# Expert tiles: row numbers copied ahead of the take, input weights issued ahead of output weights

### Which function is being tuned?

```python
# layer 0: 16 experts, hidden 512
h1 = jnp.einsum('bsd,edh->bseh', x, w1)
h2 = jnp.einsum('bsd,edh->bseh', x, w2)
hidden = silu(h1) * h2
expert_out = jnp.einsum('bseh,eho->bseo', hidden, w3)
y = jnp.einsum('bseo,bse->bso', expert_out, dispatch)     # two experts per node
# layer 1: 8 experts, hidden 512
h = gelu(xf @ w1 + bb1)          # per expert
y = h @ w2 + bb2
out = acc + we[:, None] * y
```

### What does the change do?

VectorE's `mark` (the note copy) moves ahead of the take of the tile before. It no longer waits for the scatter that last used the buffer, but for the take that last read the note. The take first waits for that scatter and copies the home numbers to a new tile `aim`, from which GpSimd scatters. SyncE's loop is rewritten: the input weights of tile i are issued ahead of the output weights of tile i-1, and the expert number and the fresh flag are read for each of the two.

```diff
@@ -1267,7 +1267,7 @@
         wi = [sb(f"wi{n}", [P, 2, 2, hidden]) for n in range(nw)]
         wo = sb("wo", [P, 2, HB, D])
         xin, xT, out, sums = sb("xin", [P, 2, WIDE]), sb("xT", [P, 2, D]), sb("out", [P, 2, D]), sb("sums", [P, 2, D])
-        note = sb("note", [P, 2, 2])
+        note, aim = sb("note", [P, 2, 2]), sb("aim", [P, 2])
         gate, hid = sb("gate", [P, 2, hidden]), sb("hid", [P, 2, hidden])
         if b_in is not None:
             bias_in, bias_out = sb("bias_in", [P, 2, HB]), sb("bias_out", [P, 2, D])
@@ -1277,8 +1277,8 @@
         more = 1 if b_in is not None else 0
         loaded_x, loaded_out = ([s(f"{name}_loaded_{w}{k}") for k in range(2)] for w in ("x", "out"))
         loaded_in = [[s(f"{name}_loaded_in{n}{k}") for k in range(2)] for n in range(nw)]
-        turned_s, copied, hidden_s, gated, ready, made, taken, noted, weighed = (
-            s(f"{name}_{n}") for n in ("turned", "copied", "hidden", "gated", "ready", "made", "taken", "noted", "weighed"))
+        turned_s, copied, hidden_s, gated, ready, made, taken, noted, weighed, aimed = (
+            s(f"{name}_{n}") for n in ("turned", "copied", "hidden", "gated", "ready", "made", "taken", "noted", "weighed", "aimed"))
         sent_home = [s(f"{name}_sent_home{k}") for k in range(2)]
         block = x.enter_context(nc.Block())
 
@@ -1300,38 +1300,49 @@
 
         @block.sync
         def _(sp):
-            pairs = sp.value_load(g.route.pairs[0:1, 1:2], min_val=FEWEST + 1, max_val=tiles // 2)
-            with sp.Fori(0, pairs) as j:
-                for k in range(2):
-                    i = 2 * j + k
-                    e = sp.value_load(g.route.expert[0:1, bass.ds(i, 1)], min_val=0, max_val=w_out.shape[0] - 1)
-
-                    fresh = sp.value_load(g.route.fresh[0:1, bass.ds(i, 1)], min_val=0, max_val=1)
-                    one = lambda a: a[bass.ds(e, 1)]
-                    sp.wait_ge(hidden_s, done(i) - 2)
+            def whose(i):
+                e = sp.value_load(g.route.expert[0:1, bass.ds(i, 1)], min_val=0, max_val=w_out.shape[0] - 1)
+                return (lambda a: a[bass.ds(e, 1)]), sp.value_load(g.route.fresh[0:1, bass.ds(i, 1)], min_val=0, max_val=1)
+
+            def load_in(i, k):
+                one, fresh = whose(i)
+                sp.wait_ge(hidden_s, done(i) - 2)
+                settle(sp, c)
+                if more:
+                    sp.wait_ge(ready, done(i) - 2)
                     settle(sp, c)
+                with sp.If(fresh > 0):
+                    for n in range(nw):
+                        sp.dma_start(wi[n][:, k], one(w_in[n]).rearrange("o (b p) f -> p (o b) f", p=P)).then_inc(loaded_in[n][k], 16)
                     if more:
-                        sp.wait_ge(ready, done(i) - 2)
-                        settle(sp, c)
-                    with sp.If(fresh > 0):
-                        for n in range(nw):
-                            sp.dma_start(wi[n][:, k], one(w_in[n]).rearrange("o (b p) f -> p (o b) f", p=P)).then_inc(loaded_in[n][k], 16)
-                        if more:
-                            with nc.allow_non_contiguous_dma(reason="one value per hidden column"):
-                                sp.dma_start(bias_in[:, k, :], one(b_in).rearrange("o (b p) -> p (o b)", p=P)).then_inc(loaded_in[0][k], 16)
-                    with sp.If(fresh < 1):
-                        for n in range(nw):
-                            sp.sem_inc(loaded_in[n][k], 16 * (1 + more))
-                    sp.wait_ge(made, done(i) - 2)
+                        with nc.allow_non_contiguous_dma(reason="one value per hidden column"):
+                            sp.dma_start(bias_in[:, k, :], one(b_in).rearrange("o (b p) -> p (o b)", p=P)).then_inc(loaded_in[0][k], 16)
+                with sp.If(fresh < 1):
+                    for n in range(nw):
+                        sp.sem_inc(loaded_in[n][k], 16 * (1 + more))
+
+            def load_out(i, k):
+                one, fresh = whose(i)
+                sp.wait_ge(made, done(i) - 2)
+                if more:
+                    sp.wait_ge(taken, done(i) - 2)
+                settle(sp, c)
+                with sp.If(fresh > 0):
+                    sp.dma_start(wo[:, k], one(w_out).rearrange("o (b p) f -> p (o b) f", p=P)).then_inc(loaded_out[k], 16)
                     if more:
-                        sp.wait_ge(taken, done(i) - 2)
-                    settle(sp, c)
-                    with sp.If(fresh > 0):
-                        sp.dma_start(wo[:, k], one(w_out).rearrange("o (b p) f -> p (o b) f", p=P)).then_inc(loaded_out[k], 16)
-                        if more:
-                            sp.dma_start(bias_out[:, k, :], one(b_out).to_broadcast([P, D])).then_inc(loaded_out[k], 16)
-                    with sp.If(fresh < 1):
-                        sp.sem_inc(loaded_out[k], 16 * (1 + more))
+                        sp.dma_start(bias_out[:, k, :], one(b_out).to_broadcast([P, D])).then_inc(loaded_out[k], 16)
+                with sp.If(fresh < 1):
+                    sp.sem_inc(loaded_out[k], 16 * (1 + more))
+
+            def step(i, k, n, first=False, last=False):
+                load_in(i, k)
+                if not first:
+                    load_out(i - 1, 1 - k)
+                if last:
+                    load_out(i, k)
+
+            steps(sp, step)
+            settle(sp, c)
 
         @block.gpsimd
         def _(pool):
@@ -1340,8 +1351,9 @@
 
             def step(i, k, n, first=False, last=False):
                 pool.wait_ge(taken, done(i))
+                pool.wait_ge(aimed, i + 1)
                 settle(pool, c)
-                nc.gpsimd.indirect_dma_start(home, bass.IndirectOffsetOnAxis(ap=note[:, k, 0:1].bitcast(I32), axis=0),
+                nc.gpsimd.indirect_dma_start(home, bass.IndirectOffsetOnAxis(ap=aim[:, k:k + 1].bitcast(I32), axis=0),
                                              out[:, k, :], None).then_inc(sent_home[k], 16)
 
             n = steps(pool, step)
@@ -1446,12 +1458,14 @@
 
             def mark(i, k, n):
                 ve.wait_ge(loaded_x[k], (n + 1) * 16)
-                ve.wait_ge(sent_home[k], (n + 1) * 16)
+                ve.wait_ge(taken, done(i) - 2)
                 nc.vector.tensor_copy(note[:, k, :], xin[:, k, D:WIDE]).then_inc(noted, 1)
 
             def take(i, k, n):
                 ve.wait_ge(made, done(i))
                 ve.wait_ge(noted, i + 1)
+                ve.wait_ge(sent_home[k], (n + 1) * 16)
+                nc.vector.tensor_copy(aim[:, k:k + 1], note[:, k, 0:1]).then_inc(aimed, 1)
                 got = ps_o[k][:, 0:D]
                 if more:
                     nc.vector.tensor_tensor(sums[:, k, :], got, bias_out[:, k, :], ALU.add).then_inc(weighed, 1)
@@ -1464,9 +1478,9 @@
                     ve.wait_ge(gated, i + 1)
                     ve.wait_ge(made, done(i) - 2)
                     nc.vector.tensor_tensor(hid[:, k, :], gate[:, k, :], ps_h[1][k][:], ALU.mult).then_inc(ready, 1)
+                mark(i, k, n)
                 if not first:
                     take(i - 1, 1 - k, before(k, n))
-                mark(i, k, n)
                 if last:
                     take(i, k, n)
 
```

### Where does the old version spend its time?

The page is one execution under the profiler, slowest core; times in us unless marked ns, Lnnn a source line. Parts: engine busy times, 40 slices in busy tenths (PEclk is TensorE's granted clock), DMA queues, the critical chain, the costliest instruction groups (busy, mean ns, idle before and its releaser), DMA issues. The chain is left out here.

```text
span 4900.8 us, 60313 instructions
## 1 busy us (share of the span) xinstructions
PE 2769.4 (57%) x12606; PEld 2337.1 (48%) x12606; DVE 2172.2 (44%) x8513; ACT 1074.9 (22%) x3843; POOL 2449.6 (50%) x2496
## 2 busy tenths in 40 slices
PE   0037677744799996443995445553525555541663
PEld 0013577742799996222884333433313333321553
DVE  4124544443444444450213357677456766641112
ACT  0000011100222221010110134344314444410221
POOL 2421677774666666204111277677447777704113
PEclk9569555556555555556998566565556677755997
DMA  7110333342332233103354032232223333402433
GB/s 183 9 55 20 80 100 100 99 102 58 80 83 79 79 84 90 35 2 114 122 173 155 21 56 53 43 56 52 42 61 98 97 96 97 93 1 87 111 93 122
DMA packets 251583, 389.78 MB, mean 80 GB/s; under 512 B 94521, under 2 KB 167064, under 8 KB 251414
## 3 DMA queue, kind: packets, MB, share of 16 engines
q0 software_dynamic: 106192, 275.13, 22.1%
q1 hardware_dynamic: 90298, 74.98, 5.3%
q10 hardware_dynamic: 54924, 38.11, 3.3%
HBM read 327.89 MB, written 60.12 MB: 79 GB/s over the span
## 5 line engine op out<-in xcount | busy, mean ns | idle before, releaser
L818 POOL DMA_INDIRECT sage_rows<-table_y,sage_idx x960 | 977.6, 1018 | 428.2 <-issue 284.2
L2007 PE MATMUL g_ps<-g_scaled,ident 128*128 128x132 f32 (+1 forms) x1920 | 610.4, 488 | 696.2 <-ACT g_scaled L1993 695.0
L2007 PEld LDWEIGHTS g_ps<-g_scaled,ident 128*128 128x128 f32 x1920 | 452.5, 289 | 868.5 <-ACT g_scaled L1993 599.9
L1917 POOL DMA_INDIRECT g_rows<-table_g,g_idx x480 | 524.3, 1092 | 184.9 <-issue 145.6
L1917 POOL DMA_INDIRECT g_rows<-table_l,g_idx x480 | 479.0, 998 | 199.4 <-issue 139.9
L1993 ACT ACTIVATE g_scaled<-g_rows,g_weight 128x66 f32<-128x66 f32 (+1 forms) x1920 | 535.3, 361 | 0.8 <-PE g_ps L2007 0.7
L927 PE MATMUL kf_m<-v,kf_feat 128*128 (+2 forms) x2000 | 404.3, 382 | 121.2 <-DVE kf_feat L890 121.2
L927 PEld LDWEIGHTS kf_m<-v,kf_feat 128*128 128x128 f32 (+1 forms) x2000 | 392.7, 311 | 134.2 <-issue 127.9
L1001 PEld LDWEIGHTS qf_y<-mix,qf_featT 128*128 128x128 f32 (+1 forms) x2000 | 448.2, 333 | 0.0
L1001 PE MATMUL qf_y<-mix,qf_featT 128*128 128x33 f32 (+1 forms) x2000 | 435.2, 390 | 0.0
L1344 POOL DMA_INDIRECT home<-e_out,e_note x112 | 107.6, 961 | 591.1 <-DVE e_out L1460 573.4
(11 more groups left out here) (464 smaller groups left out, 3566.6 us busy)
## 6 DMA issues: line engine op xcount, KB each, us to landing
e_wi<-in_L_ffn_w_dram SPq DMA_DIRECT2D x52, 512.0 KB, 4.2
sage_rows<-table_y,sage_idx POOLq DMA_INDIRECT x960, 2.8
e_xin<-sorted ACTq DMA_DIRECT2D x116, 129.0 KB, 2.1
e_wo<-in_L_ffn_w_dram SPq DMA_DIRECT2D x26, 512.0 KB, 4.0
e_wi<-in_L_ffn_W_dram SPq DMA_DIRECT2D x17, 512.0 KB
e_wo<-in_L_ffn_W_dram SPq DMA_DIRECT2D x17, 512.0 KB, 4.4
sorted<-clear_zero ACTq DMA_DIRECT2D x1, 8448.0 KB, 43.0
g_rows<-table_l,g_idx POOLq DMA_INDIRECT x480
```

What stands on the lines that cost most here:

```text
L818: nc.gpsimd.indirect_dma_start(rows_[:, q % SAGE_RING, u, :], None, table, bass.IndirectOffsetOnAxis(ap=idx[:, q // 4, k:k + 1], axis=0)). ...
L1917: nc.gpsimd.indirect_dma_start(rows_[:, q, u, :], None, table, bass.IndirectOffsetOnAxis(ap=idx[:, q // 4, k:k + 1], axis=0)).then_inc(gat ...
L2007: last = nc.tensor.matmul(ps[k % BANKS][:, 0:W], c.ident[:], scaled[:, k % 2, u, :], start=(u == 0), stop=(u == GROUP - 1))
```

### What were the times without the change?

| what | value |
|---|---|
| time, median of 3 runs | 4898.59 us (4886.5 to 4899.97) |
| the profiled execution: its own time / span | 4902.67 us / 4900.8 us |
| granted TensorE clock, mean | 0.65 |
| layer 0 experts, first to last scatter's input | 2301.1 to 2644.0 us, 58 tiles |
| layer 1 experts, first to last scatter's input | 4523.4 to 4839.1 us, 54 tiles |
| one tile's output matmuls (`give`), both layers | 1.89 us |
| layer 1: SyncE's issue of an output bias (0.38 us) and of the next input weight | at 4651.29 and 4654.10 us |
| layer 1: the same tile's note copy on VectorE | 4657.32 us, 0.16 us long |

### What was predicted before the run?

The prediction took TensorE's transfer waits, chiefly the row load's loop in the second expert stage, as the bound. Savings of 58 + 11 + 8 + 4 = 81 us, less some 8, gave 73 us: 4825 us, between 4798 and 4868.

### Faster or slower?

Change in run time: -2.3%.

| what | before | with the change |
|---|---|---|
| time, median | 4899.28 us (4886.5 to 4901.16) | 4787.35 us (4776.16 to 4789.75) |
| ratio to before | | 0.9772 (0.975 to 0.9795) |
| the profiled execution: its own time / span | 4902.67 / 4900.8 us | 4776.16 / 4774.4 us |
| layer 0 experts, first to last output multiplication | 342.9 us | 318.7 us |
| between the two expert stages, code untouched | 1879.4 us | 1859.5 us |

The kernel is 112 us faster, well beyond the forecast of 74 us. The two expert stages give 24.2 + 83.0 = 107 us. The stretch between them holds the same code and took 1859.5 to 1879.4 us in the six profiled executions of this study, and the profiled execution above is the shortest of them there by luck (20 us); the medians carry about 5 us from outside the experts.

The account below looks back on a forecast made before the run.

Parts of the forecast that it names:

- The main cause: Second expert stage: row loads wait for the note, copied after the previous tile's take; 77.9 us of TensorE waits over 51 tiles.
- the sum: Both expert stages: savings of 58 + 11 + 8 + 4 = 81 us, less some 8, giving 73 us.
- 69 us forecast: Second expert stage: 58 us gained from row waits and 11 us from input weights issued ahead of output weights.
- 58 was forecast: Second expert stage: of 77.9 us of row wait some 20 us stay, so 58 us are gained.
- 11 + 4 us: Input weights issued ahead of output weights: 11 us back in the second expert stage, 4 us in the first.
- Keeping 20 us of the row wait: Second expert stage: overlapping loads on fresh-weight tiles and ScalarE's activation before the copy leave some 20 us of row wait.
- The floor: Second expert stage: TensorE's own work, 2.05 + 0.44 and 1.89 us, is 4.38 us a tile against about 5.9 now.
- 12 us was forecast: First expert stage: 8 us back of 12.6 us of row waits, 4 us of 10.3 us of weight waits.
- The deduction of 8 us: Both expert stages: the same bytes come in less time, so some 8 us come off the 81 us.
- SyncE's second pair of register loads, the way to a slower kernel: SyncE's weight issues could need 6.3 us a tile, 0.4 over today's pace, on 112 tiles: 4943 us; slower 0.06.

### Why the prediction had the cause and missed the size

**The main cause was named rightly.** In layer 1's experts every tile waited for its rows, because their load was issued only behind the take of an output, and that take stood behind the output matmuls that follow the transpose of the rows before. TensorE waited 77.9 us at 51 transposes before and 3.1 us at 2 after the change. With the note moved ahead of the take and the weights' order left as it was, the kernel took 4826.64 us against 4897.33 us: 71 of the 112 us, and layer 1's experts fell from 315.7 to 249.8 us. On top of the new weights' order the earlier note is worth more still, 4917.05 - 4787.35 = 130 us.

**What failed is the sum.** It gave each named wait a saving of its own and took TensorE's own work as fixed. TensorE's busy time fell by 12.7 us in layer 1 and 5.4 us in layer 0, 18 us in all, for which the sum had no term; that is the largest part of the 38 us by which the forecast fell short. Idle time beyond the forecast makes about 8 us (2 us in layer 1, 6 us in layer 0), the 8 us taken off for transfers in less time did not show, and some 5 us lie outside the experts, where the same code took between 1859.5 and 1879.4 us from one execution to the next. That layer 1's idle time came out near the forecast (71 us gone, 69 us forecast) is luck: the rows gave 74.8 us where 58 was forecast, the weights and biases gave nothing where 11 was.

**The weights' order was sized as a small gain of its own, 11 + 4 us; it has none, and a large one together with the note.** Alone it made the kernel 20 us slower (4917.05 us, ratio 1.0039). On top of the earlier note it brings 4826.64 - 4787.35 = 39 us. A loop that comes round once a tile hides whatever is shorter than itself: as long as the rows were late, weights that came earlier only meant a longer wait for rows; once the rows were in time, weights were what TensorE waited for (34.8 us in layer 1 with the note alone, against 22.6 us before). In layer 0 the order then took away most of the idle time that was left (19.9 us to 5.6 us). In layer 1 it took away only 5 us of idle time and 12 us of busy time: with the note alone the longest weight waits, up to 5.1 us, were followed by matmuls at the lower clock (0.92 over the stage), with the whole change no wait for a transfer was over 2.25 us and the clock stayed at 1.00. The prediction gave each wait its own saving and added them; 71 and -20 make 51, and the two together made 112.

**Keeping 20 us of the row wait was too careful, and by the wrong means.** The prediction let the load start at the end of ScalarE's copy. It starts behind the end of the transposes, 0.92 to 0.98 us ahead of that in a run of tiles without waits. Held back to the copy's end, the row wait is 17.6 us, near the forecast, but the stage takes only 3.1 us more (one execution), since time waited at the rows is no longer waited at the weights and biases (9.2 us in place of 23.9). So a wait that is left is not a cost that is left.

**The floor was wrong.** The prediction added the durations of a tile's three groups of matmuls, 2.05 + 0.44 + 1.89 = 4.38 us, and saw room down to that. A tile without fresh weights takes 3.73 us from start to start. The durations were read where TensorE had waited (2.05 and 0.44 us there, 1.95 and 0.38 us in a run of tiles without waits), and modelled ends overlap the next group's start. The stage as a whole came to 232.7 / 53 = 4.39 us a tile, the supposed floor, with 30.7 us of idle time still in it. No term of the sum was taken from the floor.

**Layer 0 gave 24.2 us where 12 us was forecast.** The sum took 8 us of a row wait of 12.6 us and 4 us of a weight wait of 10.3 us. The first came as forecast (4.7 us are left); the second wait went altogether. In all 17.6 of 23.2 us of idle time went, with 5.4 us of busy time on top. It needed both parts of the change as well: the note alone gave 5.6 us, the weights' order alone cost 4.8 us.

**The deduction of 8 us, for the same bytes in less time, did not show.** Layer 1 moved 133 GB/s after against 98 GB/s before, with TensorE never waiting over 2.25 us for a transfer, against up to 3.7 us before. Whether the 23.9 us still waited for weights and biases hold some of it, no run separates.

**SyncE's second pair of register loads, the way to a slower kernel, did not decide it,** though the order that brings them did cost 20 us when it came alone. There the waits show rows, not SyncE: the stages lost time to 98.2 us of row wait, and to a clock of 0.93 in place of 0.98, as matmuls behind the longest waits ran at the lower clock. In layer 0, where the clock was 1.00, the row wait grew from 12.6 to 30.1 us, more than the weight wait of 10.3 us that it replaced; the row loads there took 3.0 us in the median against 2.1 us. Why they took longer was not tried.

### What carries over to other kernels?

When two waits stand in one loop, their savings do not add: the shorter fix can be worth nothing, or cost a little, until the longer loop is opened, and then be worth more than its own wait. A wait that is taken away can also give back clock, and the busy time that the profile counts shrinks with it; here by 18 of the 107 us. To forecast the sum, find the loop that would set the pace next, and take a tile's floor from start to start where nothing is waited for, not from the sum of durations. A buffer that is read late by something slow (here a scatter's list, read until it lands) closes a loop of its own; a copy of 0.15 us opened it and was worth 36 us.

### What did the runs show of the hardware?

Over the whole of layer 1, ScalarE issued a transfer that stands behind a copy in its program before that copy ended: 0.92 to 0.98 us before where the copy stood behind an activation, 0.14 to 0.15 us before where it did not (issue at 4488.67, copy's end at 4488.44 + 0.37). It came 0.24 to 0.38 us behind the end of the transposes, for whose semaphore the copy waits, also where these came late (end at 4487.90 + 0.44, issue at 4488.67). To hold it back took a wait for the copy itself, after which it was issued 0.23 us behind the copy's end (4634.15 against 4633.53 + 0.39). A row load of 129 KB took 2.1 us from issue to landing in the median before the change and 2.3 us after it. The Trainium skill, "DMA: Bandwidth & Descriptors", section "Anatomy of one DMA — SWDGE (gpsimd) path", gives about 2.0 us as the fixed part of one transfer, measured on the path that GpSimd issues. The 2.1 us here are close to that, but they are from ScalarE's queue and hold the time of the bytes too. TensorE's granted clock was 0.50 of 2.4 GHz, the lower of its two levels, after an idle time of 3.10 us in the kernel with the weights' order alone, and eight output matmuls took 3.47 us there against 1.89 us at full clock.
